# Logits in one PSUM bank, and the routing work of both token chunks reordered in an attention and mixture-of-experts kernel

### What is the reference?

```python
# x: 4 x 256 x 128 (1024 tokens of 128), ctx_2048: 4 x 256 x 256; all float32
x = x + attention(layernorm(x), ctx)   # 16 heads of 64, a null key and value, Wout, layernorm of the result
h = layernorm(x)
logits = h @ router_w.T + router_b     # 8 experts
topk_vals, topk_idx = top_k(logits, 2)
topk_w = softmax(topk_vals)
for e in range(8):
    cw = sum(where(topk_idx == e, topk_w, 0), axis=-1)
    y = gelu(h @ w1[e].T + b1[e]) @ w2[e].T + b2[e]     # 128 -> 512 -> 128
    out = out + y * cw[:, None]
x = x + layernorm(out + h) * ln_w + ln_b
```

### What does the change do?

On ScalarE, start_sum (the copy into acc) becomes part of input_transposed, and VectorE's low part waits for it. The logits of both chunks use bank Ob. On TensorE logits(0) goes behind the output projection, input_transposed(1), logits(1) and gates_transposed(1) come one unit earlier or ahead of down(u). On VectorE hidden(0) goes ahead of gates(0), and several routing steps move by a unit. Two weight splits move.

```diff
@@ -153,7 +153,6 @@
         XPARTS = [((0, 1), S[:, 1, 1, 0:N]), ((1, 3), Rb[:, :]), ((3, 4), Ob[:, 0:N])]
         Hb = [S[:, 0, 0, :], S[:, 0, 1, :], S[:, 1, 0, :], S[:, 1, 1, :]]
         Yb = [Tb[:, 0, :], Tb[:, 1, :]]
-        LOGITS = [Tb[:, 1, :], Ob[:, :]]
 
         GROUPS = [range(0, CT), range(CT, CT + QT), range(CT + QT, TILES)]
 
@@ -384,7 +383,7 @@
                     if last and p in (3, 5):
                         tail_power(0, (p - 3) // 2)
                     if last:
-                        split_lo(*{1: (0,), 2: (1, 2), 3: (3,), 4: (), 5: (4,), 6: (5, 6, 7), 7: (8,)}[p])
+                        split_lo(*{1: (0,), 2: (1, 2), 3: (3,), 4: (), 5: (4,), 6: (5, 6, 7), 7: (8, 9)}[p])
                 if not last:
                     scale(b + 1, 2)
 
@@ -394,9 +393,9 @@
 
             gap(0)
             tail_power(1, 0)
-            split_lo(9)
+            split_lo(10)
             tail_power(1, 1)
-            split_lo(10, 11)
+            split_lo(11)
             tail_power(2, 0)
             tail_power(2, 1)
             pool.wait_ge(x1_ok, len(GROUPS))
@@ -513,9 +512,6 @@
                 act.wait_ge(xn2T_mm, c + 1)
                 act.activation(xn2T[:, 0, c * CH:(c + 1) * CH], bank[:, :], ACT.Copy).then_inc(xn2T_hi, 1)
 
-            def start_sum(c, bank):
-
-                act.wait_ge(xn2T_lo, c + 1)
                 act.wait_ge(wout_lo, 1)
                 act.wait_ge(nw_mm, 1)
                 act.activation(acc[:, c * CH:(c + 1) * CH], bank[:, :], ACT.Copy).then_inc(acc_ok, 1)
@@ -558,12 +554,11 @@
                         qk_part(b + 1, p - 1, Rb[:, :])
                     if not with_values:
                         next_probabilities(p)
-                    if last and p < UNITS - 1:
-                        split_hi(*{1: (0, 1), 2: (2,), 3: (3,), 4: (4, 5), 5: (6, 7), 6: (8,)}[p])
+                    if last:
+                        split_hi(*{1: (0, 1), 2: (2,), 3: (3,), 4: (4, 5), 5: (6, 7), 6: (8,), 7: (9,)}[p])
                 o_part(b, UNITS - 1)
                 if last:
-                    start_sum(0, S[:, 0, 1, :])
-                    split_hi(9)
+
                     act.activation(spare[:], mhalf[:, 0:1], ACT.Gelu)
                 if not last:
                     exps(b + 1, 2, None)
@@ -598,10 +593,8 @@
                     split_hi(12, 13)
                 elif u == 3:
                     split_hi(14, 15)
-                elif u == 6:
+                elif u == 5:
                     input_transposed(1, Rb)
-                elif u == 7:
-                    start_sum(1, Rb)
 
 
         @block.tensor
@@ -780,12 +773,11 @@
             def logits(c):
                 if c == 0:
                     pe.wait_ge(rw_lo, 1)
-                    pe.wait_ge(pt_sb, UNITS * B)
-                    pe.wait_ge(pt_sb2, UNITS * B)
+                    pe.wait_ge(o_lo, UNITS * B + 1)
                 pe.wait_ge(xn2T_lo, c + 1)
                 for t in range(CT):
                     tok = slice((c * CT + t) * P, (c * CT + t + 1) * P)
-                    last = products(LOGITS[c][:, t * E:(t + 1) * E], [[xn2T[:, r, tok] for r in range(2)]],
+                    last = products(Ob[:, t * E:(t + 1) * E], [[xn2T[:, r, tok] for r in range(2)]],
                                     [[rw_s[:, r, :] for r in range(2)]])
                 last.then_inc(lg_mm, 1)
 
@@ -845,8 +837,6 @@
                     scores(b + 1, 3, None)
                     transposes(b + 1, 1, None)
                     pe.wait_ge(qk_lo, UNITS * (b + 2) - 1)
-                if last:
-                    logits(0)
                 project(b, S[:, 1, 0, :] if last else Rb)
                 if not last:
                     attend(b + 1, 0)
@@ -904,26 +894,25 @@
                                      Hs[:, y_, FC + f, cols], start=i == 0, stop=i == len(steps) - 1)
                 last.then_inc(w2_done, 1)
 
+            logits(0)
             pe.wait_ge(pnT_sb, 3)
-            pe.wait_ge(acc_ok, 1)
             up(0)
             gates_transposed(0)
             for u in range(UNITS_E - 1):
                 up(u + 1)
                 if u == 1:
-                    pe.wait_ge(lg_ok, 1)
                     outputs(2)
+                elif u == 4:
+                    input_transposed(1, Rb)
                 elif u == 5:
-                    input_transposed(1, Rb)
+                    pe.wait_ge(cwT_ok, 1)
+                    logits(1)
+                elif u == 7:
+                    gates_transposed(1)
                 elif u == 9:
                     pe.wait_ge(cwT_ok, 2)
                     sums_transposed(0)
                 down(u)
-                if u == 6:
-                    pe.wait_ge(cwT_ok, 1)
-                    logits(1)
-                elif u == 7:
-                    gates_transposed(1)
             last_down(0)
             last_down(1)
             sums_transposed(1)
@@ -1136,13 +1125,13 @@
 
             def input_transposed(c, bank):
                 tok = slice(c * CH, (c + 1) * CH)
-                dve.wait_ge(xn2T_hi, c + 1)
+                dve.wait_ge(acc_ok, c + 1)
                 lo_part(xn2T[:, 1, tok], bank[:, :], xn2T[:, 0, tok]).then_inc(xn2T_lo, 1)
 
             def largest(c):
 
                 dve.wait_ge(lg_mm, c + 1)
-                dve.tensor_tensor(lg[:], LOGITS[c][:, 0:CT * E].rearrange("p (t e) -> p t e", t=CT),
+                dve.tensor_tensor(lg[:], Ob[:, 0:CT * E].rearrange("p (t e) -> p t e", t=CT),
                                   rb_b[:, None, :].to_broadcast([P, CT, E]), ALU.add).then_inc(lg_ok, 1)
                 dve.wait_ge(lg_ok, c + 1)
                 for i in range(CT):
@@ -1276,37 +1265,35 @@
             null_transposed(2, S[:, 0, 0, :])
             largest(0)
             output_statistics(1)
+            hidden(0)
             gates(0)
+            gates_transposed(0)
             attended(1)
-            gates_transposed(0)
-            hidden(0)
-            input_statistics(1)
             for u in range(UNITS_E - 1):
                 hidden(u + 1)
-                if u == 6:
-                    input_transposed(1, Rb)
-                elif u == 7:
-                    gates(1)
-                elif u == 8:
-                    gates_transposed(1)
                 gated(u)
                 if u == 0:
-                    experts_input(1)
+                    input_statistics(1)
                 elif u == 1:
                     output_statistics(2)
+                    experts_input(1)
                 elif u == 2:
                     attended(2)
                     split_lo(12)
+                    input_statistics(2)
                 elif u == 3:
-                    input_statistics(2)
                     split_lo(13)
+                    experts_input(2)
                 elif u == 4:
-                    experts_input(2)
+                    input_transposed(1, Rb)
                     split_lo(14)
                 elif u == 5:
+                    largest(1)
                     split_lo(15)
                 elif u == 6:
-                    largest(1)
+                    gates(1)
+                elif u == 7:
+                    gates_transposed(1)
                 elif u == 9:
                     sum_statistics(0)
                 elif u == 10:
```

### What did one profiled run look like?

How to read it: one execution, slowest core, us unless ns; L and a number is a source line. 1 busy time by engine, 2 the same in 40 slices (tenths; PEclk the granted TensorE clock), 3 DMA queues, 4 the chain that set the end, 5 groups by cost and what they waited for, 6 DMA issues and landing times.

```text
span 312.7 us, 5956 instructions
## 1 busy us (share of the span) xinstructions
PE 287.2 (92%) x1940; PEld 230.3 (74%) x1940; DVE 227.9 (73%) x581; ACT 223.3 (71%) x573; POOL 122.2 (39%) x215
## 2 busy tenths in 40 slices
PE   5877999999999999999999985999998979999991
PEld 5776887787787788787887763777886767877870
DVE  2798487877467775578583578786889876299886
ACT  3665577877577785678784788689999755868960
POOL 2696377524235424235422767927102610010001
PEclk9798999999999999999999999999999979999997
DMA  7910600000000000000000022422212100221220
GB/s 210 398 40 1 199 6 2 0 2 0 2 0 0 0 0 0 0 0 0 0 0 2 0 69 67 134 71 74 62 36 60 40 0 2 67 69 36 69 67 34
DMA packets 7763, 14.23 MB, mean 46 GB/s; under 512 B 944, under 2 KB 1968, under 8 KB 7744
## 3 DMA queue, kind: packets, MB, share of 16 engines
q1 hardware_dynamic: 7456, 13.67, 13.7%
q10 hardware_dynamic: 288, 0.32, 0.3%
HBM read 13.43 MB, written 0.56 MB: 45 GB/s over the span
## 4 chain that ended last, share of the span: by engine, by line
PE 63%; DVE 15%; ACT 11%; issue 6%; POOL 1%; DMA 1%; SPq 1%; DVEq 0%; ACTq 0%; POOLq 0%
PE Rb L613 20%; PE Ob L666 9%; PE Tb L653 8%; PE S L613 7%; PE S L641 7%; ACT V L587 6%; PE Tb L883 5%; DVE QK L946 4%; PE Tb L613 2%; DMA V<-in_wq 1%; ACT big L532 1%; DVE xn L961 1%; ACT QK L591 1%; ACT Pr L457 1%; DVE xn L968 1%
## 5 line engine op out<-in xcount | busy, mean ns | idle before, releaser
L314 POOL TENSOR_SCALAR Pr<-Pr,rden 128x256 f32<-128x256 f32 x128 | 59.2, 483 | 91.2 <-DVE rden L1045 91.2
L457 ACT ACTIVATE Pr<-S,nm 128x256 f32<-128x256 f32 x128 | 58.8, 480 | 0.0
L946 DVE TENSOR_TENSOR QK<-V,QK 128x512 fp32r<-128x512 f32 x64 | 41.9, 687 | 12.7 <-ACT QK L591 12.6
L587 ACT ACTIVATE V<-S,cols_sb 128x512 f32<-128x512 f32 x64 | 43.1, 674 | 10.8 <-PE S L613 8.0
L613 PE MATMUL S<-xn2T,big 128*128 128x512 f32 x192 | 48.3, 400 | 0.2 <-ACT V L587 0.2
L883 PE MATMUL Tb<-QK,big 128*128 128x512 f32 x180 | 44.2, 395 | 0.1
L613 PEld LDWEIGHTS S<-xn2T,big 128*128 128x128 f32 x192 | 36.3, 192 | 8.5 <-ACT V L587 1.0
L591 ACT ACTIVATE QK<-V 128x512 fp32r<-128x512 f32 x64 | 40.5, 632 | 2.9
L1033 DVE TENSOR_REDUCE mx<-S 128x4 f32<-128x1024 f32 x32 | 39.1, 1222 | 2.2 <-PE S L641 0.8
L883 PEld LDWEIGHTS Tb<-QK,big 128*128 128x128 f32 x180 | 33.8, 190 | 8.1 <-issue 0.9
L360 POOL TENSOR_TENSOR rstd<-ve,mhalf 128x2 f32<-128x2 f32 (+1 forms) x9 | 8.3, 927 | 75.2 <-DVE ve L956 75.2
(11 more groups left out here) (164 smaller groups left out, 419.0 us busy)
## 6 DMA issues: line engine op xcount, KB each, us to landing
Wraw<-in_w_t SPq DMA_DIRECT2D x16, 256.0 KB, 3.0
Pr<-cw_scratch SPq DMA_DIRECT2D x16, 256.0 KB, 3.3
Wraw<-in_wv SPq DMA_DIRECT2D x2, 512.0 KB, 8.8
PT<-in_wk SPq DMA_DIRECT2D x1, 768.0 KB, 7.1
acc<-in_wout SPq DMA_DIRECT2D x1, 512.0 KB, 10.1
V<-in_wq SPq DMA_DIRECT2D x1, 384.0 KB, 5.3
x_sb<-in_x SPq DMA_DIRECT2D x1, 384.0 KB, 7.5
yT<-in_ctx_t SPq DMA_DIRECT2D x1, 384.0 KB, 8.0
```

The costliest lines, as they stand in the source:

```text
L314: last = pool.tensor_scalar(Pr[:, p % 2, h, q, :], Pr[:, p % 2, h, q, :], rden[:, p % 4, h * QT + q:h * QT + q + 1], 1.0, ALU.mult, ALU.mult)
L457: last = act.activation(Pr[:, p % 2, h, q, :], S[:, p % 2, h, q * M:(q + 1) * M], ACT.Exp, bias=nm[:, p % 4, i:i + 1], scale=SCALE, accum_ ...
L587: act.activation(Hf[:, f, :], Hb[f], ACT.Gelu, bias=b1_sb[:, place(u)[0] * FC + f:place(u)[0] * FC + f + 1]).then_inc(gelu_done, 1)
L946: return dve.tensor_tensor(dst, full, hi.bitcast(F32), ALU.subtract)
```

### How long did it take before?

| what | value |
|---|---|
| time, median of 3 runs (lowest to highest) | 314.64 us (313.37 to 315.72) |
| the profiled execution's own time | 314.64 us |
| its span | 312.7 us |
| mean granted TensorE clock | 0.978 |
| TensorE matmul busy | 287.2 us, 92% |
| VectorE / ScalarE / GpSimd busy | 227.9 / 223.3 / 122.2 us |

### What was predicted before the run?

The prediction took TensorE as the limit in the expert stage, with ScalarE close behind. It summed 5.3 - 3.1 = +2.2 us, plus another 2 us for the clock, to about +4.2: 318.8 us, range 315.8 to 321.8.

### Faster or slower?

Change in run time: +1.3%.

The changed kernel takes 317.9 us (median of 4 runs, 316.94 to 318.61) against 314.14 us before. The ratio is 1.0132, 95% interval 1.0095 to 1.0169: slower by 1.3%. Medians are over all runs; the ratios leave out slow ones, which took over 1.5% more than the fastest of the same kernel.

The account below looks back on a forecast made before the run.

Parts of the forecast that it names:

- A new wait of about 5 us ahead of up(1): Chunk 0: VectorE does hidden(0), then gates(0) in 1.1 us, so up(1) can't start before about 212 us.
- About 1.2 us later start of up(0): Before up(0): logits(0), 1.3 us, follows project, which still waits for the last O part; 1.2 us more.
- A long silence lowers TensorE's clock, 2 us: Behind the new wait: a 5 us TensorE silence should lower its clock as the 1.9 us wait did, another 2 us.
- Part of the wait absorbed: First units: up(1) and up(2) no longer wait for ScalarE, so up(3) starts about 5.3 us later.
- full clock: 3 us back: Chunk 1: input and logits a unit earlier shorten waits of 1.3, 1.9 and 0.6 us and end 1.7 to 2 us clock loss.
- the forecast 1.8 and 1.1: Chunk 1 waits left: about 1.8 us before the input's transposes, about 1.1 before those of the gates.
- the 3.1 of the sum: Chunk 1's gain as entered in the total: 5.3 - 3.1 = +2.2 us, before the new silence's clock loss.
- 7.3 (5.3 and 2 for the clock): Losses up to up(3): its start about 5.3 us later, and another 2 us for the clock lowered by the silence.

Follow-up runs that it names:

- the swap alone: Kernel before, with only VectorE's hidden(0) moved ahead of gates(0), gates_transposed(0) and attended(1): 319.63 us against 314.43 us, ratio 1.0149.

### Why the time rose, and where the prediction was right and wrong

The main cause is the order of VectorE's work for the first expert unit. TensorE's program still has the transposes of chunk 0's gates between up(0) and up(1), while VectorE now finishes the low parts of the first hidden layer before it computes those gates. TensorE stood 5.69 us for them, and ran up(1) at the low clock behind it, in 5.00 us where it takes 3.0. With that order alone put back the changed kernel took 312.12 us, 0.8% less than the kernel before (ratio 0.9919, 0.9893 to 0.9944), not 1.3% more. With that order alone brought into the kernel before it took 319.63 us (ratio 1.0149). The rest of the change, taken together, is a gain.

The prediction was 318.8 us, range 315.8 to 321.8, slower; measured were 317.9 and, a second time, 318.54 us. Point by point, with times between starts of TensorE's products:

- A new wait of about 5 us ahead of up(1), as the low parts of the first hidden layer come first and six gate operations of 1.1 us follow: right in kind, a little small. The low parts ended near 210.4 us, the gates needed 1.9 us there and not 1.1, and the wait was 5.69 us.
- About 1.2 us later start of up(0), from the logits behind the projection and the held-back O part: the traces show 0.73 us, counted from the first outputs(1) product, which stands ahead of both. With the logits put back as well the kernel took 312.83 us, not distinguishable from 312.12 us, so this term wasn't isolated.
- A long silence lowers TensorE's clock, 2 us: right. The granted clock was 0.55 in the stretch of the gate transposes and up(1). With 24 unread products in the wait, the clock there was full, up(1) took 3.02 us, and the kernel took 316.27 us against 318.54 us in the same rounds. The Trainium skill ("TensorE: Matmul & The Clock Gate", section "What's actually happening") says that being throttled is the default and activity releases it; this comparison agrees. By the Trainium skill's same page (section "Wait — 56ns, not 53.3ns?") back-to-back products of 512 columns start 426.7 ns apart at the lower clock and 215.7 ns apart at the full one. In the changed kernel up(1) ran at 4.83 us / 12 = 402 ns, partly at either level, and steady units at 2.72 us / 12 = 227 ns; where this is above the page's 215.7 ns, the measurement stands.
- Part of the wait absorbed, since up(1) and up(2) no longer wait for ScalarE: small. From up(0) to up(3) the change added 7.48 us. The wait and the clock make 5.69 + 1.97 (up(1) at 4.83 us from start to start against 2.86 with the order put back) + 0.31 (the gate transposes, 0.67 against 0.36) = 7.97, so some 0.5 us was absorbed.
- The failed step is "full clock: 3 us back", from chunk 1's input and logits coming a unit earlier. The logits' wait did go, and the waits left were 2.0 and 0.9 us, close to the forecast 1.8 and 1.1. But the clock fell behind the 2.0 us wait: 4.58 us for a down product that took 3.0 us with the order put back. From up(3) to up(9) only 0.96 us came back. The term was also too large by itself. Its waits give 3.8 - 2.9 = 0.9 us and its clock 1.7 to 2, which is 2.6 to 2.9 and not the 3.1 of the sum. The clock loss before was 1.6 us (up and down product behind the logits' wait 7.35 us from start to end, 5.71 at full clock with the swap alone). With the order put back and the clock full, 2.15 us came back.
- Missing from the prediction: the end of the kernel. Chunk 1's gates reach VectorE in time now, its wait for their way through DRAM fell from 4.7 to 0.2 us, ScalarE doesn't wait for VectorE any more, and up(9) to the end is 1.63 us shorter (49.54 us against 51.17). It isn't the work of a late TensorE: with the order put back TensorE reaches up(9) earlier than before, and the stretch is 49.51 us; with the logits put back as well it is 49.56. The swap alone in the kernel before keeps the DRAM wait (4.6 us) and takes 51.67 us, but 1.6 us of that is a slow up(9) behind a wait of 2.22 us (4.42 us from start to start against 2.84), so that run doesn't decide it. That the earlier gates are the cause is read from the waits; no run changed them alone.

The terms missed offset each other: 8.2 us (0.73 + 7.48) added up to up(3) where 7.3 (5.3 and 2 for the clock) were forecast, and 2.6 us (0.96 + 1.63) back where 3.1 were forecast, 5.6 us net in the profiles against 4.2. The medians moved by 3.8 and 4.6 us. That the total came out better than its parts is partly luck: the end of the kernel, which was left out, gave 1.63 us, more than the 1.2 us that the low clock kept from chunk 1 (39.88 against 38.69 from up(3) to up(9)).

### What carries over to other kernels?

When work moves on one engine, look at the fixed program order of the engine that consumes it: here one transpose stayed between two large products while its producer moved behind low parts that ended 3.7 us after the first of them. If the consumer is the engine that sets the time, price the wait and the slow clock behind it apart, and expect the clock's share (here 2 us behind a 5.7 us wait) to come on top. And when a result is brought to an engine earlier, look also for what goes on from it, such as a trip through DRAM whose landing sets a wait several units later.

### What did the runs show of the hardware?

The clock behind a wait of about 2 us isn't settled by the wait's length. Behind the 1.99 us wait for chunk 1's input, the next product took 4.58 us in both profiles of the changed kernel, and 2.99 to 3.01 us in the kernel with the order put back and in both profiles with the first wait filled. In the kernel before, a wait of 1.3 us was followed by full speed and one of 1.89 us by 4.32 us for an up product; with the swap alone in that kernel an equal wait of 1.89 us was followed by full speed (3.00 us) and one of 2.22 us by 4.58 us. With the order and the logits both put back, a wait of 2.45 us was followed by 2.99 us. Nor does a long silence earlier decide it: the kernel before had the low clock without one, and with the swap alone full clock followed the 1.89 us wait 45 us behind a silence of 4.88 us. What decides it stays open.

A full clock didn't always give back what the low clock had cost. With the swap alone, the up and down product behind the logits' wait were 1.6 us faster than before, and TensorE's next wait, for VectorE's gates, was 1.65 us longer (2.22 against 0.57). From up(3) to up(9) that kernel was only 0.43 us shorter.

A low-clock stretch also came behind a shorter wait: in one execution (the order and the logits both put back) the 24 products of the projection took 4.50 us where 3.1 us is usual, with a wait of 0.66 us and 12 products of 8 columns ahead of them. The cause stays open.

Small VectorE operations were slower beside GpSimd. The first gate operation took 0.71 us in the changed kernel, where it began at 210.39 us, 0.05 us behind the start of a GpSimd subtraction (the row below), and 0.16 us with the order put back, where it began at 207.63 us. Changed kernel, timeline:

```profile
210.34 1.41 POOL L351 TENSOR_TENSOR big<-Wraw,big 128x256 fp32r<-128x256 f32 x2 [2.39 <-ACT big L528]
```

The order put back, timeline:

```profile
207.63 0.16 DVE L1153 TENSOR_SCALAR g<-ge 128x4 f32<-128x4 f32 x1
```

The third gate operation took 0.43 against 0.16 us in the same two traces, and the two together make the 0.8 us by which the gates took longer than forecast. All four executions with that order in the changed kernel show it (first operation 0.70 to 0.72 us, each begun 0.05 us behind the start of a GpSimd subtraction). With the swap alone in the kernel before, the same operations also followed hidden(0), but GpSimd was idle there, and the first took 0.16 us and the third 0.16 us. The link is read from the times of the rows; no run changed GpSimd's work alone.
